# A four-stage graph network on eight cores: loads and weight splitting in smaller pieces, the last graph's weighted sums and final steps rewritten, issue orders and filler counts redone

## The chip, the cores and the metric

The kernel runs on all 8 cores of one Trainium2 chip. Each core works on its own 4 of the 32 graphs and exchanges nothing with the others. The metric is the device time in microseconds of the slowest core.

## What is computed

For each graph there are 256 nodes of 128 features, `x`, and a weighted adjacency matrix `adj` of 256 x 256. Four layers follow each other, each ended by a residual sum and a layer norm:

```python
x = _layernorm(x + _L0(x, adj, ...))   # gate*norm*(adj @ (x@theta*norm)) + (1-gate)*(x@W_h), elu
x = _layernorm(x + _L1(x, adj, ...))   # ((1+eps)*x + adj@x) -> relu(@W1+b1) @ W2 + b2
x = _layernorm(x + _L2(x, adj, ...))   # 1x1 conv, 17-tap conv; exp(-dist)*adj @ relu(x@w_msg); GRU of both
x = _layernorm(x + _L3(x, adj, ...))   # 8-head attention: q, k, v, edge bias, mask, softmax, @ W_o
```

In the attention each head has 16 features; the weights of a head are a 256 x 256 matrix, and a head's output is this matrix times the head's values, divided by the row sums.

## The kernel before, in words

A graph's 256 nodes are two tiles (T = 2) of 128 rows; each matrix of 128 x 256 is one operand. The kernel is written without a scheduler: every engine (`sync`, `gpsimd`, `scalar`, `vector`, `tensor`) has its list of calls, one call per step and graph, and an engine runs its list strictly in that order, waiting at the head of a step on semaphores for what the step reads or overwrites. So `front_exp(1)` is step `front_exp` of the core's graph 1, and what stands behind a waiting step on its engine waits too. The four layers of the four graphs are interleaved in these lists, so that TensorE has the convolutions of one graph while another is in its softmax.

The SP queue issues all loads at the start, in the order of the lists: per graph `adj`, `xT`, `x`, `adjT`, and between them the constants, which lie in one packed array: `w0` (front layer), `layer_const` (`w1`, `w2`, `wmsg`, `wv`, `wo` and two rows; 576 KB), `split_const` (960 KB) and `conv2` (1088 KB). The weights of `split_const` and `conv2` are used as a pair of rounded values: ScalarE writes the high part (`split_weights`, L413, one instruction over 1920 columns; `split_conv2`, L418, in four parts), VectorE (L806) or GpSimd (L317) the rest.

TensorE fills waits with `keep_busy(n)` (L1228): n multiplications of zeros, whose result nobody reads.

Layer 1 of a graph: `gin_aggregate` (L1273, L1275), `keep_hT` on ScalarE (L454), `gin_hidden` (L1283), `hidden` on ScalarE (L460), `gin_out` (L1290), the norm of graph n (VectorE L876, L811, L814; GpSimd `layer_norm(1, n)` L297, L299; VectorE L819), `turn_x2` (L1221). GpSimd also makes the root for the degree norm of layer 0, `degree_norm(g)`, from the sums that ScalarE's `degree(g)` (L424) makes, and ScalarE's `front_hom(g)` (L432) needs it.

Attention of a graph, per head h: `scores` (L1450, heads in pairs, four passes each), `shift` on VectorE (L998), `exponentials` on ScalarE (L558, two of 128 x 256), `turn_weights` (L1470, four transposes into a PSUM bank), `keep_turned` (L566 on ScalarE for even heads of the last graph, L1007 on VectorE for odd ones), and after four heads `weigh` (L1489): for these four at once the values with a column of ones, 32 columns a head, stand in the array and the 256 columns of the turned weights stream through. The result has the heads' features in its rows, so it is copied (`keep_sums`, L571), turned back (`turn_sums`, L1497), divided (L1013, L1015), turned (`turn_o`, L1221), copied (`keep_oT`, L575), multiplied by `wo` (`project`, L1507), summed and normed (`finish_sum`, `finish_norm`), and stored. All these steps take both tiles of the graph together; for the last graph nothing lies beside them.

```python
            def weigh(a, group):
                ...
                for k in range(T):
                    for h in heads:
                        rows = ROWS * (h % GH)
                        last = pe.matmul(att[rows:rows + ROWS, group * N:(group + 1) * N], v_one[:, k, h],
                                         weightsT[:, h, k * N:(k + 1) * N], start=k == 0, stop=k == T - 1)
```

In a profile each product of two f32 operands shows as two matmul rows with a weight load (PEld) each; a transpose shows as one.

Of the kernel before, what the change touches and what calls it, by code (L numbers as in the profile page):

```python
# [21 lines left out]
ALU = mybir.AluOpType  # L22
# [3 lines left out]
P = 128  # L26
# [3 lines left out]
N = 256  # L30
# [21 lines left out]
SPLIT_PARTS = [("conv1", D), ("wse", P), ("whh", 3 * D), ("wih", 6 * D), ("wq", HEADS * ROWS), ("wk", HEADS * ROWS)]  # L52
# [5 lines left out]
LAYER_START, SPLIT_START = START["w1"], START["conv1"]  # L58
SPLIT = TOTAL - SPLIT_START

SPLIT_COLUMNS = [slice(0, START["whh"] - SPLIT_START), slice(START["whh"] - SPLIT_START, START["wq"] - SPLIT_START),
                 slice(START["wq"] - SPLIT_START, SPLIT)]
# [6 lines left out]
def gnn_stack_kernel(nc, x, xT, adj, adjT, packed, conv2, out):  # L69
    ctx = ExitStack()  # L70
    with ctx:
# [137 lines left out]

        def turn_bank(a, h):  # L210
            return lb if a == BATCH - 1 and h % 2 else turned
# [5 lines left out]
        def kept(a, h):  # L217
# [7 lines left out]
            w0_hom w0_het front_const layer_const split_const conv2_loaded w_hi w_lo conv2_hi conv2_lo setup_dve setup_chain minus_half minus_we bn_var bn_rstd stored  # L225
# [23 lines left out]
        def _(sp):  # L249
# [35 lines left out]
            for g in range(BATCH):  # L285
# [3 lines left out]
            sp.wait_ge(ready["stored"], 16 * BATCH)  # L289

        @block.gpsimd
        def _(pool):
# [46 lines left out]

            def front_less1(g):  # L340
# [4 lines left out]
            def residual_bias(n):  # L345

                pool.wait_ge(ready["x1"], T * (n + 1))
                if n == 0:
                    pool.wait_ge(ready["layer_const"], 16)
                else:  # L350
                    pool.wait_ge(y_ready[1], n)
# [11 lines left out]
            batch_norm_roots()  # L363
            degree_norm(1)
            layer_norm(0, 0)
            front_less1(1)
            residual_bias(0)
            degree_norm(2)
            front_less1(2)
            layer_norm(0, 1)  # L370
            layer_norm(1, 0)
            split_conv2(0)
            split_conv2(1)
            degree_norm(3)
            front_less1(3)
            residual_bias(1)
            split_conv2(2)
            split_conv2(3)
            layer_norm(1, 1)
            layer_norm(0, 2)  # L380
            gru_sum(0)
            residual_bias(2)
            layer_norm(2, 0)
# [3 lines left out]
            layer_norm(2, 1)  # L387
            edge_bias(2, 6)
            edge_bias(2, 7)
            residual_bias(3)  # L390
            layer_norm(1, 3)
            gru_sum(2)
            layer_norm(2, 2)
            layer_norm(3, 0)
            edge_bias(3, 0)
            gru_sum(3)
            layer_norm(2, 3)
            edge_bias(3, 1)
# [1376 lines left out]
```

## Time and profile before

| | |
|---|---|
| time, median of 2 runs | 152.01 us (151.75 to 152.27) |
| the profiled execution: its own time | 153.38 us |
| its spans (first to last instruction), 8 cores | 149.6 to 151.6 us |
| PE busy, weight loads busy (slowest core) | 136.7 us (90%), 119.5 us (79%) |
| DVE, ACT, POOL busy | 114.8 us (76%), 107.1 us (71%), 53.7 us (35%) |
| bytes moved | 6.91 MB, nearly all in the first 25 us |

The page describes the slowest core of the one profiled execution, here core 6. The execution's own time is 1.8 us more than that core's span. Busy PE is not PE at its peak, since a matmul's row also holds its latency; the pace is read from starts of neighbouring rows.

### The profile page before, as it was taken

How to read it: one execution, taken by the hardware profiler on the slowest of the kernel's cores; microseconds unless marked ns; L12 is line 12 of the kernel's file. 1: busy time of each engine (PE TensorE's matmuls, PEld its weight loads, DVE VectorE, ACT ScalarE, POOL GpSimd, SP SyncE). 2: the span in 40 equal slices, each digit the busy share in tenths (PEclk: the TensorE clock that was granted, in tenths of full speed). 3: DMA queues.
4: the chain of work that ended last, by engine and by line, in shares of the span. 5: the costliest groups of instructions: out<-in, count | busy, mean ns of one | idle time of the engine just before them, and what ended most of it. 6: DMA issues, size and time to landing. Idle time of an engine off the chain costs nothing.

```text
span 151.6 us, 3290 instructions; the slowest of 8 cores (149.6 to 151.6 us)
## 1 busy us (share of the span) xinstructions
PE 136.7 (90%) x1111; PEld 119.5 (79%) x1111; DVE 114.8 (76%) x386; ACT 107.1 (71%) x252; POOL 53.7 (35%) x84
## 2 busy tenths in 40 slices
PE   6976999999999999999999999999999779888630
PEld 6965988898999988897997889999798566566320
DVE  5037286999889988898567777988798999998431
ACT  3233357895267588999896999998899897599110
POOL 0244317398614200042265002222041599950202
PEclk9996999999999999999999999999999999999975
DMA  2799994000000000000000000000010000100101
GB/s 76 222 280 322 312 290 131 2 2 4 0 0 0 0 4 0 2 2 4 0 0 4 0 2 0 6 0 0 4 35 0 0 0 0 41 0 2 38 1 35
DMA packets 5809, 6.91 MB, mean 46 GB/s; under 512 B 416, under 2 KB 5408, under 8 KB 5664
## 3 DMA queue, kind: packets, MB, share of 16 engines
q1 hardware_dynamic: 5792, 6.70, 14.6%
q8 instruction: 9, 0.15, 0.4%
q14 instruction: 8, 0.07, 0.1%
HBM read 6.18 MB, written 0.52 MB: 44 GB/s over the span
## 4 chain that ended last, share of the span: by engine, by line
PE 62%; DVE 10%; ACT 6%; issue 4%; POOL 1%; POOLq 1%; DVEq 0%; ACTq 0%
PE layer_bank_b L1328 15%; PE turn_bank L1470 7%; PE score_bank L1450 5%; PE att_bank L1489 5%; ACT weights L558 3%; PE layer_bank_a L1359 2%; PE node_bank L1290 2%; PE node_bank L1221 2%; DVE weights L998 2%; ACT weightsT L566 1%; DVE stats L811 1%; PE node_bank L1273 1%; PE node_bank L1283 1%; PE node_bank L1402 1%; PE layer_bank_a L1204 1%
## 5 line engine op out<-in xcount | busy, mean ns | idle before, releaser
L558 ACT ACTIVATE weights<-weights,lowest 128x256 f32<-128x256 f32 x64 | 28.1, 501 | 3.9 <-DVE lowest L998 3.9
L297 POOL TENSOR_SCALAR var_eps<-moments 128x2 f32<-128x2 f32 x16 | 4.7, 296 | 49.7 <-DVE moments L814 49.6
L1470 PE MATMUL turn_bank<-consts,weights 128*128 128x128 f32 x112 | 17.3, 278 | 2.7 <-ACT weightsT L566 2.2
L998 DVE CUSTOM_DVE_ANT_0 weights<-score_bank,mask 128x256 f32<-128x256 f32 x44 | 16.4, 419 | 4.0 <-PE score_bank L1450 2.4
L1470 PEld LDWEIGHTS turn_bank<-consts,weights 128*128 128x128 f32 x112 | 12.3, 141 | 5.3 <-issue 2.6
L550 ACT ACTIVATE score_bank<-adj_in,minus_we 128x512 f32<-128x512 f32 x22 | 15.0, 689 | 1.3 <-DVE k_lo L976 1.2
L1228 PE MATMUL layer_bank_c<-c_hi 128*128 128x256 f32 x78 | 12.9, 326 | 1.2 <-DVE c_hi L775 1.2
L566 ACT ACTIVATE weightsT<-turn_bank 128x512 f32<-128x512 f32 x20 | 11.8, 592 | 2.5 <-PE turn_bank L1470 2.4
L1228 PEld LDWEIGHTS layer_bank_c<-c_hi 128*128 128x128 f32 x78 | 11.8, 228 | 1.2 <-DVE c_hi L775 1.2
L299 POOL TENSOR_TENSOR rstd<-var_eps,minus_half 128x2 f32<-128x2 f32 x16 | 11.6, 727 | 1.3
L329 POOL TENSOR_TENSOR edge<-edge,mask 128x512 f32<-128x512 f32 x10 | 11.6, 1162 | 0.8
L326 POOL TENSOR_SCALAR edge<-adj_in,minus_we 128x512 f32<-128x512 f32 x10 | 6.9, 694 | 10.7 <-DVE mask L828 10.5
L1328 PE MATMUL layer_bank_b<-c_lo,conv_hi 128*128 128x256 f32 x68 | 9.6, 288 | 0.3 <-DVE c_lo L895 0.3
L1328 PE MATMUL layer_bank_b<-c_hi,conv_hi 128*128 128x256 f32 x68 | 9.8, 291 | 0.0
L1450 PE MATMUL score_bank<-k_hi,q_minus 32*128 32x256 f32 x56 | 8.7, 328 | 0.6 <-issue 0.5
L1328 PE MATMUL layer_bank_b<-c_hi,conv_lo 128*128 128x256 f32 x68 | 9.2, 284 | 0.0
L1328 PEld LDWEIGHTS layer_bank_b<-c_lo,conv_hi 128*128 128x128 f32 x68 | 8.6, 190 | 0.5 <-DVE c_lo L895 0.5
L1328 PEld LDWEIGHTS layer_bank_b<-c_hi,conv_hi 128*128 128x128 f32 x68 | 8.6, 189 | 0.4 <-issue 0.4
L1328 PEld LDWEIGHTS layer_bank_b<-c_hi,conv_lo 128*128 128x128 f32 x68 | 8.5, 189 | 0.0
L1489 PE MATMUL att_bank<-weightsT,v_one 128*32 128x256 f32 x128 | 8.4, 385 | 0.0
L1450 PEld LDWEIGHTS score_bank<-k_hi,q_minus 32*128 32x128 f32 x56 | 5.3, 182 | 3.6 <-issue 0.9
L358 POOL TENSOR_TENSOR n_plus_x<-nT,x2T 128x256 f32<-128x256 f32 x4 | 3.6, 912 | 11.9 <-ACT nT L517 11.9
(235 smaller groups left out, 394.7 us busy)
## 6 DMA issues: line engine op xcount, KB each, us to landing
weightsT<-in_conv SPq DMA_DIRECT2D x1, 1088.0 KB, 13.4
adj_in<-in_adj SPq DMA_DIRECT2D x4, 256.0 KB, 8.6
adjT_in<-in_adjT SPq DMA_DIRECT2D x4, 256.0 KB, 8.4
consts<-in_packed SPq DMA_DIRECT2D x1, 960.0 KB, 10.7
consts<-in_packed SPq DMA_DIRECT2D x1, 576.0 KB, 9.1
xT_in<-in_xT SPq DMA_DIRECT2D x4, 128.0 KB, 8.5
x_in<-in_x SPq DMA_DIRECT2D x4, 128.0 KB, 8.2
out<-result SPq DMA_DIRECT2D x4, 128.0 KB, 2.3
```

What stands on the lines that cost most here:

```text
L299: pool.tensor_tensor(dst, shifted, minus_half[:], ALU.pow).then_inc(dst_ready, 1)
L326: pool.tensor_scalar(edge[:, place], adj_in[:, a].rearrange("p t m -> p (t m)"), minus_we[:, h:h + 1], 1.0, ALU.mult, ALU.mult).then_inc(r ...
L329: pool.tensor_tensor(edge[:, place], edge[:, place], mask[:, a % 2], ALU.add).then_inc(ready["edge"], 1)
L550: act.activation(score_bank(a, h)[:], adj_in[:, a].rearrange("p t m -> p (t m)"), ACT.Copy, scale=minus_we[:, h:h + 1]).then_inc(ready["se ...
L558: act.activation(cols, cols, ACT.Exp, bias=lowest[:, h, t:t + 1], scale=-1.0).then_inc(ready["weight"], 1)
L566: act.activation(weightsT[:, h], turn_bank(a, h)[:], ACT.Copy).then_inc(ready["weightT_act"], 1)
L998: dve.tensor_tensor_reduce(out=weights[:, h % GH, cols], in0=score_bank(a, h)[:, cols], in1=bias[:, cols], scale=1.0, scalar=HUGE, op0=ALU ...
L1228: pe.matmul(lc[:, 0:N], c1_hi[:, 0:P], c1_hi[:, 0:N], start=True, stop=True)
L1328: last = pe.matmul(lb[:, 0:N], w[:, k * D:(k + 1) * D], c[:, k:k + N], start=w is conv2_hi and c is c1_hi and k == 0, stop=w is conv2_lo a ...
L1450: last = pe.matmul(score_bank(a, h)[:, t * N:(t + 1) * N], q_minus[rows, group, t * P:(t + 1) * P], k[rows, group], start=not seeded and k ...
L1470: last = pe.transpose(turn_bank(a, h)[:, k * N + t * P:k * N + (t + 1) * P], weights[:, h % GH, t * N + k * P:t * N + (k + 1) * P], const( ...
L1489: last = pe.matmul(att[rows:rows + ROWS, group * N:(group + 1) * N], v_one[:, k, h], weightsT[:, h, k * N:(k + 1) * N], start=k == 0, stop ...
```

## The change

- **Loads.** `layer_const` becomes `gin_const` (320 KB), `msg_const` (128 KB) and, with `wq` and `wk`, `head_const` (384 KB); `split_const` becomes `conv1_const` (128 KB), `gru_const` (576 KB) and part of `head_const`. `xT`, `adj`, `adjT` of a graph come before its `x`, and `conv2` comes before the GRU's weights. There are 24 loads instead of 21.
- **Splitting.** ScalarE's `split_weights` is three instructions of 256, 1152 and 512 columns instead of one of 1920, at three places.
- **Last graph.** `weigh(3, ·)`, `keep_sums(3)` and `turn_sums(3)` go. `last_weigh(h)` takes one head: the turned weights stand in the array, 128 columns at a time, and the head's 17 columns (16 values and the ones) stream; the result has nodes in its rows. The steps behind it (`last_turn_o`, `keep_last_oT`, `last_project_o`, `last_sum`, `last_norm`, `last_result`, and the store) go tile by tile, each tile with its own PSUM bank.
- **Order.** All five lists are reordered in places, and `keep_busy` goes from 18, 22, 21, 4, 7, 6 (78) to 20, 29, 10, 11, 3, 8, 5, 7, 2 (95).

```diff
-            load_graph(1)
-            load_consts(LAYER_START, SPLIT_START, "layer_const")
-            load_graph(2)
-            load_consts(SPLIT_START, TOTAL, "split_const")
+            load_adj(1)
+            load("xT", xT_in[:, 1], xT[1], 1)
+            load_adjT(1)
+            load_consts(START["w1"], START["wmsg"], "gin_const")
+            load_x(1)
+            load("xT", xT_in[:, 2], xT[2], 2)
+            load_adj(2)
+            load_consts(START["conv1"], START["whh"], "conv1_const")
+            load_consts(START["wmsg"], START["wv"], "msg_const")
+            load_adjT(2)
             sp.dma_start(conv2_w, conv2).then_inc(ready["conv2_loaded"], 16)
-            load_graph(3)
...
+            for t in range(T):
+
+                sp.wait_ge(ready["result"], T * (BATCH - 1) + t + 1)
+                sp.dma_start(out[BATCH - 1][t * P:(t + 1) * P], result[:, BATCH - 1, t]).then_inc(ready["stored"], 16)
...
-            def split_weights():
-                act.wait_ge(ready["split_const"], 16)
-                act.activation(w_hi[:], consts[:, SPLIT_START:], ACT.Copy).then_inc(ready["w_hi"], 1)
+            def split_weights(part):
+                act.wait_ge(ready[SPLIT_LOADS[part]], 16)
+                cols = SPLIT_COLUMNS[part]
+                act.activation(w_hi[:, cols], consts[:, SPLIT_START:][:, cols], ACT.Copy).then_inc(ready["w_hi"], 1)
...
+            def keep_last_oT(t):
+                act.wait_ge(ready["o_pT"], BATCH + t)
+                act.activation(oT_all[:, t * P:(t + 1) * P], last_turn[t][:, 0:P], ACT.Copy).then_inc(ready["oT_all"], 1)
...
+            def last_sum(t):
+                dve.wait_ge(ready["wo_p"], BATCH + t)
+                dve.tensor_tensor(y[3][:, t], last_project[t][:, 0:D], x3[:, (BATCH - 1) % 2, t], ALU.add).then_inc(y_ready[3], 1)
+                dve.wait_ge(y_ready[3], BATCH + t)
+                dve.bn_stats(stats[3][:, t], y[3][:, t]).then_inc(stats_ready[3], 1)
+                dve.wait_ge(stats_ready[3], T * (BATCH - 1) + t + 1)
+                dve.bn_aggr(moments[3][:, t], stats[3][:, t]).then_inc(moments_ready[3], 1)
...
+            def last_weigh(h):
+
+                if h == 0:
+                    pe.wait_ge(ready["v_one"], BATCH)
+                pe.wait_ge(*kept(BATCH - 1, h))
+                for t in range(T):
+                    for k in range(T):
+                        last = pe.matmul(node[:, t * N + h * ROWS:t * N + h * ROWS + HD + 1], weightsT[:, h, k * N + t * P:k * N + (t + 1) * P],
+                                         v_one[:, k, h, 0:HD + 1], start=k == 0, stop=k == T - 1)
+                if h == HEADS - 1:
+                    last.then_inc(ready["o_p"], 1)
+
+            def last_turn_o(t):
+                pe.wait_ge(ready["o"], BATCH + t)
+                pe.transpose(last_turn[t][:, 0:P], o[:, t], const("ident")).then_inc(ready["o_pT"], 1)
+
+            def last_project_o(t):
+                pe.wait_ge(ready["oT_all"], BATCH + t)
+                pe.matmul(last_project[t][:, 0:D], oT_all[:, t * P:(t + 1) * P], const("wo"), start=True, stop=True).then_inc(ready["wo_p"], 1)
...
-            keep_busy(18)
+            keep_busy(20)
             project_hom(0)
-            keep_busy(22)
+            keep_busy(29)
             project_het(0)
             front_aggregate(0)
+            keep_busy(10)
             project_het(1)
             project_hom(1)
-            keep_busy(21)
+            keep_busy(11)
             front_aggregate(1)
+            keep_busy(3)
             gin_aggregate(0)
```

TensorE's list at the start, before, from the first layer of graph 0 to the output product of its second layer (c_hi rows are fillers, L1246 and L1236 are layer 0's projections, L1257 its aggregation):

```order
L1228 MATMUL layer_bank_c<-c_hi 128x256 x22
L1246 MATMUL score_bank<-consts,xT_in 128x256 x2
L1257 MATMUL turn_bank<-hom_in,adjT_in 128x128 x4
L1246 MATMUL att_bank<-consts,xT_in 128x256 x2
L1236 MATMUL score_bank<-consts,xT_in 128x128 x2
L1228 MATMUL layer_bank_c<-c_hi 128x256 x21
L1257 MATMUL turn_bank<-hom_in,adjT_in 128x128 x4
L1273 MATMUL node_bank<-adjT_in,x 128x256 x2
L1275 MATMUL node_bank<-eye_eps,x 128x128 x2
L1228 MATMUL layer_bank_c<-c_hi 128x256 x4
L1283 MATMUL node_bank<-hT,consts 128x256 x2
```

The same place of the changed kernel (fillers are L1291 there):

```order
L1291 MATMUL layer_bank_c<-c_hi 128x256 x29
L1309 MATMUL score_bank<-consts,xT_in 128x256 x2
L1320 MATMUL turn_bank<-hom_in,adjT_in 128x128 x4
L1291 MATMUL layer_bank_c<-c_hi 128x256 x10
L1309 MATMUL att_bank<-consts,xT_in 128x256 x2
L1299 MATMUL score_bank<-consts,xT_in 128x128 x2
L1291 MATMUL layer_bank_c<-c_hi 128x256 x11
L1320 MATMUL turn_bank<-hom_in,adjT_in 128x128 x4
L1291 MATMUL layer_bank_c<-c_hi 128x256 x3
L1336 MATMUL node_bank<-adjT_in,x 128x256 x2
L1338 MATMUL node_bank<-eye_eps,x 128x128 x2
L1299 MATMUL score_bank<-consts,xT_in 128x128 x2
```

Seven fillers come in ahead of graph 0's projection, ten between graph 0's aggregation and graph 1's projection, ten go from ahead of graph 1's aggregation, and graph 2's projection stands where four fillers were.

ScalarE's list from graph 0's `hT` on, before (L424 are the degree sums of graph 2, L460 graph 0's `hidden`, L413 the weight splitting, L432 `front_hom(2)`):

```order
L454 ACTIVATE hT<-node_bank 128x256
L449 ACTIVATE mixed_exp<-mixed 128x256
L424 ACTIVATE adj_copy,deg<-adj_in 128x256 x2
L460 ACTIVATE hidT<-node_bank,consts 128x256 x2
L413 ACTIVATE w_hi<-consts 128x1920
L432 ACTIVATE hom_in<-score_bank,norm 128x128 x2
```

The same place of the changed kernel:

```order
L482 ACTIVATE hT<-node_bank 128x256
L477 ACTIVATE mixed_exp<-mixed 128x256
L488 ACTIVATE hidT<-node_bank,consts 128x256 x2
L452 ACTIVATE adj_copy,deg<-adj_in 128x256 x2
L460 ACTIVATE hom_in<-score_bank,norm 128x128 x2
L446 ACTIVATE conv_hi<-weightsT 128x512 x2
L441 ACTIVATE w_hi<-consts 128x256
```

Graph 2's degree sums now stand behind graph 0's `hidden`. GpSimd's list has in both kernels the order degree norm of graph 2, norm of layer 0 for graph 1, norm of layer 1 for graph 0.

TensorE's last rows before, from head 4 of the last graph on (L1470 turns a head's weights, L1489 is `weigh`):

```order
L1470 MATMUL turn_bank<-consts,weights 128x128 x4
L1470 MATMUL layer_bank_b<-consts,weights 128x128 x4
L1489 MATMUL att_bank<-weightsT,v_one 32x256 x16
L1497 MATMUL att_bank<-consts,oT 128x128 x4
L1221 MATMUL att_bank<-consts,o 128x128 x2
L1507 MATMUL att_bank<-consts,oT_all 128x128 x2
```

And of the changed kernel, from head 2 on (L1568 is `last_weigh`, four products a head; L1538 turns weights):

```order
L1568 MATMUL node_bank<-v_one,weightsT 128x17 x4
L1538 MATMUL layer_bank_b<-consts,weights 128x128 x4
L1568 MATMUL node_bank<-v_one,weightsT 128x17 x8
L1538 MATMUL turn_bank<-consts,weights 128x128 x4
L1538 MATMUL layer_bank_b<-consts,weights 128x128 x4
L1568 MATMUL node_bank<-v_one,weightsT 128x17 x12
L1575 MATMUL layer_bank_a<-consts,o 128x128
L1579 MATMUL score_bank<-consts,oT_all 128x128
L1575 MATMUL layer_bank_c<-consts,o 128x128
L1579 MATMUL score_bank<-consts,oT_all 128x128
```

The 16 products of `weigh` at the end have become 32 products spread over the stage, 12 of them behind the last turn; the turning back of the sums is gone, and the last four rows are two per tile.

## Rows read from the trace of the kernel before

**Rows 1.** Spans and granted clock per core: two of the eight.
```profile
core 5: 150.1 us, clock 0.988
core 6: 151.6 us, clock 0.969
```

**Rows 2.** Stretches of core 6: width, busy us of each engine, clock, DMA share, GB/s.
```profile
60.00:80.00 20.00, 20.00 (x177) 17.92 (x176) 15.55 (x60) 19.26 (x45) 6.34 (x11) 1.00 0.01 2
...
122.00:130.00 8.00, 7.27 (x75) 5.36 (x75) 7.64 (x21) 5.71 (x14) 7.40 (x11) 1.00 0.05 16
130.00:136.00 6.00, 5.40 (x58) 3.96 (x56) 5.65 (x28) 5.39 (x14) 4.67 (x5) 1.00 0.02 4
136.00:140.30 4.30, 3.58 (x34) 2.67 (x34) 3.76 (x16) 4.16 (x11) 0.19 (x1) 1.00 0.01 2
```

**Rows 3.** The same view, core 6, one stretch of 1 us.
```profile
13.00:14.00 1.00, 1.00 (x3) 0.82 (x3) 0.90 (x7) 0.29 (x2) 0.54 (x2) 0.50 1.11 314
```

**Rows 4.** Timeline, PE of core 6: start, duration, row, count, idle before.
```profile
12.71 2.05 PE L1246 MATMUL att_bank<-consts,xT_in 128*128 128x256 f32 x4 [2.33 <-DMA xT_in<-in_xT]
...
18.12 1.05 PE L1257 MATMUL turn_bank<-hom_in,adjT_in 128*128 128x128 f32 x8
```

**Rows 5.** Timeline, PE of core 0, the same stage and on.
```profile
5.91 3.21 PE L1228 MATMUL layer_bank_c<-c_hi 128*128 128x256 f32 x22
8.96 1.02 PE L1246 MATMUL score_bank<-consts,xT_in 128*128 128x256 f32 x4
...
11.09 1.10 PE L1246 MATMUL att_bank<-consts,xT_in 128*128 128x256 f32 x4 [0.22 <-DMA xT_in<-in_xT]
...
12.39 2.76 PE L1228 MATMUL layer_bank_c<-c_hi 128*128 128x256 f32 x21
15.65 1.13 PE L1257 MATMUL turn_bank<-hom_in,adjT_in 128*128 128x128 f32 x8 [0.50 <-issue]
...
20.98 1.16 PE L1290 MATMUL node_bank<-consts,hidT 128*128 128x128 f32 x8
...
25.28 0.44 PE L1221 MATMUL node_bank<-consts,x 128*128 128x128 f32 x2
```

**Rows 6.** Timeline, core 0: ScalarE's degree sums of graph 2, GpSimd's roots behind.
```profile
19.01 0.41 ACT L424 ACTIVATE adj_copy<-adj_in 128x256 bf16<-128x256 f32 x1
...
20.54 0.71 POOL L299 TENSOR_TENSOR norm<-deg_eps,minus_half 128x2 f32<-128x2 f32 x1
...
23.87 0.71 POOL L299 TENSOR_TENSOR rstd<-var_eps,minus_half 128x2 f32<-128x2 f32 x1
```

**Rows 7.** Weight loads by form, core 6: count, busy us, mean ns of one.
```profile
L1290 PEld LDWEIGHTS node_bank<-consts,hidT 128*128 128x128 f32 x32 | 3.9, 192 | 0.3 <-ACT hidT L460 0.3
L1489 PEld LDWEIGHTS att_bank<-weightsT,v_one 128*32 128x32 f32 x128 | 3.4, 109 | 2.6 <-issue 0.7
```

**Rows 8.** Pieces of the chain that ended last, core 6: start, us, what.
```profile
103.28 0.44 PE turn_bank L1470 x4
...
107.76 1.00 PE att_bank L1489 x16
108.76 0.67 PE score_bank L1450 x7
```

**Rows 9.** Timeline of the end, core 6.
```profile
129.27 0.21 PEld L1450 LDWEIGHTS score_bank<-k_hi,q_minus 32*128 32x128 f32 x2 [0.74 <-DVE q_minus L983]
...
140.20 2.02 PE L1489 MATMUL att_bank<-weightsT,v_one 128*32 128x256 f32 x32
...
142.27 0.60 ACT L571 ACTIVATE oT<-att_bank 128x512 f32<-128x512 f32 x1 [2.11 <-PE att_bank L1489]
...
143.62 0.26 DVE L1013 RECIPROCAL inv_sum<-att_bank 128x16 f32<-128x16 f32 x1 [1.85 <-PE att_bank L1497]
...
145.30 1.02 PE L1507 MATMUL att_bank<-consts,oT_all 128*128 128x128 f32 x4 [0.47 <-ACT oT_all L575]
...
148.73 0.60 DVE L819 TENSOR_SCALAR result<-y,moments,rstd 128x128 f32<-128x128 f32 x2 [1.15 <-POOL rstd L299]
```

More of the change, by code:

```diff
@@ L208, in freed @@
             return T * (HEADS * a + 2 * pair - (2 if a == BATCH - 1 else 0))
+        last_turn, last_project = (la, lc), (score[0], score[1])
         def turn_bank(a, h):
@@ L582, in _ @@
             front_gate(0)
+            degree(1)
             front_exp(0)
-            degree(1)
             front_hom(1)
@@ L705, in _ @@
             round_queries(2)
+            keep_turned(1, 5)
             seed(2, 1)
+            exponentials(1, 7)
             messages(3)
@@ L709, in _ @@
             keep_turned(1, 6)
-            exponentials(1, 7)
             round_nmpT(3)
+            exponentials(2, 0)
             seed(2, 2)
@@ L714, in _ @@
             reset_gate(3)
-            exponentials(2, 0)
             candidate(3)
@@ L732, in _ @@
             exponentials(2, 6)
+            round_queries(3)
             exponentials(2, 7)
-            round_queries(3)
             round_keys(3)
@@ L1174, in _ @@
             keep_turned(2, 5)
+            split_queries(3)
             finish_norm(1)
-            split_queries(3)
             split_keys(3)
@@ L1600, in _ @@
             conv2_lo_hi(2, 0)
+            weigh(0, 1)
             conv2_lo_hi(2, 1)
-            weigh(0, 1)
             values(1)
             scores(1, 0)
-            message(2)
+            distances(2)
             gin_aggregate(3)
-            distances(2)
             state_x(2)
-            turn_sums(0)
+            reset_x(2)
             gin_hidden(3)
             scores(1, 1)
-            reset_x(2)
+            near_sum(2)
+            gin_out(3)
             turn_weights(1, 0)
-            gin_out(3)
-            near_sum(2)
+            turn_sums(0)
+            gates_conv(2)
             turn_weights(1, 1)
-            gates_conv(2)
             gates_near(2)
             scores(1, 2)
+            turn_o(0)
             turn_x2(3)
+            update(2)
             turn_weights(1, 2)
-            turn_o(0)
-            update(2)
             embed(3)
@@ L1671, in _ @@
             weigh(2, 0)
+            values(3)
             turn_weights(2, 7)
@@ L1675, in _ @@
             weigh(2, 1)
-            values(3)
             turn_weights(3, 0)
+            scores(3, 2)
             turn_weights(3, 1)
-            scores(3, 2)
+            turn_sums(2)
+            scores(3, 3)
             turn_weights(3, 2)
-            turn_sums(2)
+            last_weigh(0)
+            turn_o(2)
             turn_weights(3, 3)
-            scores(3, 3)
-            turn_o(2)
+            last_weigh(1)
+            project(2)
             turn_weights(3, 4)
+            last_weigh(2)
             turn_weights(3, 5)
-            project(2)
+            last_weigh(3)
+            last_weigh(4)
             turn_weights(3, 6)
             turn_weights(3, 7)
-            weigh(3, 0)
-            weigh(3, 1)
-            turn_sums(3)
-            turn_o(3)
-            project(3)
+            last_weigh(5)
+            last_weigh(6)
+            last_weigh(7)
+            last_turn_o(0)
+            last_project_o(0)
+            last_turn_o(1)
+            last_project_o(1)
 def kernel(**inputs):
```

320 lines of the change are left out of this document (180 added, 140 removed).

## The prediction

> **What bounds the kernel now.** I read the cores first. Seven of the eight spans lie between 149.6 and 150.1 us, and the eighth, core 6, is 1.5 us behind the next [rows 1]. The timelines of the start say why. On core 6 the load of graph 1's `xT` landed late, TensorE stood idle for 2.33 us, and the granted clock was then 0.50 (the 1.2 GHz level) [rows 3]; the projection took 2.05 us [rows 4], where core 0 has 1.10 [rows 5], and graph 1's aggregation began at 18.12 instead of 15.65. So this profile carries a mishap of 1.5 us that other cores do not have. Outside its span the execution has 1.8 us. A quiet execution is 150.1 + 1.8 = 151.9 us, and that is where the median of 152.01 lies; the profiled 153.38 is 151.6 + 1.8. I make my sum on the quiet 151.9.
>
> Then the stretches. From 60 to 80 us PE is busy for all of 20.00 us and its weight loads for 17.92; ScalarE is at 19.26 and does not hold it up [rows 2]. It is the same from about 45 to 114 us, where neighbouring matmul rows start at their normal pace; the pieces of the chain there are TensorE's own [rows 8]. In this middle only TensorE's work counts, and the change leaves it alone but for order. Before 45 us a dependency chain between the engines sets the time, with fillers in the waits. From 122 to 130 us it is VectorE, 7.64 of 8 us. From 130 to 140.3 us ScalarE is busy 5.39 + 4.16 = 9.55 of 10.3 us with the last graph's softmax, TensorE's loads only 3.96 + 2.67 = 6.63: TensorE has room there, but not unlimited room [rows 2]. From 142.2 us on nothing overlaps: one short step after another until 149.33 us [rows 9], and a store.
>
> **Start, from core 0's rows.** The 22 fillers ahead of graph 0's projection end at 8.96. A filler costs 0.12 us (21 in 2.76, with 0.28 of latency) [rows 5]; seven more and two more at the very start, these at up to 0.2, are 1.2 us: 10.15. What before filled 8.96 to 11.09 less 0.22 of wait is 1.9 us of work: 12.05. Ten fillers, 1.25: 13.3; here they cover the gap in which core 6 lost its clock. The projections of graph 1 (11.09 to 12.39) take 1.3: 14.6. Eleven fillers, 1.35: 15.95, against 15.65 before: +0.3. Three more fillers: the next aggregation is +0.4 to +0.6, and from there to `gin_out(0)` (20.98) the chain of copies and products is the same; the fillers in it hide. I take +0.4.
>
> Behind it comes the step that I price highest here. Graph 2's degree sums started at 19.01, in a wait of ScalarE [rows 6]; now they stand behind graph 0's `hidden`, so at about 21.3. Sums (1.2) and root (0.95) end at 23.4; GpSimd's order then has graph 1's root and only third graph 0's, each about 0.95: 25.4, against 23.87 + 0.71 = 24.6 before [rows 6]. Graph 0's `turn_x2` moves from 25.28 [rows 5] to about 26.1: +0.8. Part of it comes back: the split in pieces frees ScalarE of one long instruction, the x2T remainder no longer waits behind `front_mix(2)` on VectorE, and `project_hom(3)` (0.45) leaves the space ahead of the convolution, though it is only moved behind. I book +0.5 at 45 us; the bounds are -1.0 (all waits of this stage vanish) and +1.5. As the middle is TensorE's own work, this passes on one to one.
>
> The loads are hidden: all bytes land by about 25 us in both orders and `conv2` is first read later. Their price is nothing as long as `xT` and `adjT` of a graph land before its step; if that cover is gone it is what core 6 shows, 2.3 us and the clock.
>
> **122 to 130 us.** `round_queries(3)` and `split_queries(3)` move ahead of one step each, and edge terms go earlier on GpSimd; `values(3)` (0.7) moves ahead of the last turn of graph 2. Scores of graph 3 waited 0.74 us for `q_minus` at 129.27 [rows 9]; I expect both moves to cancel. 0, bounds -0.8 and +0.5.
>
> **The last graph's sums.** No row shows a 128-column f32 load with 17 columns streaming. The nearest: a load of 128 columns takes 192 ns, one of 32 columns 109 [rows 7]; the difference, 83 ns for 96 columns, is 0.86 ns a column, so loads of 128 columns can follow each other every 0.11 us however short the stream is. A head has 4 products, 8 loads: 0.88 us, eight heads 7.0 us, for the 2.02 us of `weigh(3, ·)` [rows 9]. The lower bound is the pace of L1489's rows, 16 in 1.00 us [rows 8], 0.0625 a pair and 0.5 a head; the upper bound is no overlap at all, 0.192 a pair, 1.54 a head. I take 0.11, since it comes from the load itself, and pairs of 128 columns run there too (4 transposes in 0.44 [rows 8]).
>
> The Trainium skill, TensorE: Matmul & The Clock Gate, Back-to-back issue gap, has a stream of load and matmul pairs at about 81 ns each for 128 columns; by that a head would be an estimated 0.65 us and the eight 1.8 us less than mine. This trace's f32 pairs do not agree, at 110 ns and more.
>
> Now the stage as TensorE's list has it, from 129.3 us [rows 9]: scores of four heads together 0.73, `weigh(2, 1)` 1.00, two more score pairs 1.34, eight turns 3.5, the turning of graph 2's sums 0.44, its `turn_o` and `project` 0.65: 7.7 us. With 7.0 for the heads 14.7, and about 0.9 of waits (first exponentials, first copy): the division can start at 144.9, where it started at 143.62 [rows 9]. TensorE has become the bound of this stage: +1.3. Of this, the removed copy and turning back (142.2 to 143.6) are already counted. ScalarE alone would have let it start at about 141.9.
>
> The steps behind: 143.62 to 149.33 is 5.7 us. Tile by tile, with half the columns in each step, but two tiles through the same engines (the second turn waits behind the first product), I get 5.0: -0.7. The last product ran at half clock (1.02 us for four rows [rows 9]); with TensorE busy up to 144.9 that may go. The last store is 64 KB instead of 128: -0.15, bounds 0 and -0.3.
>
> Sum: 151.9 + 0.5 + 0 + 1.3 - 0.7 - 0.15 = 152.85 us. **Forecast 152.8 us**, no change that can be told.
>
> **Rivals.**
> - *Short pairs are cheap.* At 0.0625 a pair the stage needs 3.0 us less, ScalarE stays its bound (9.55 of 10.3 us speak for it), the division starts at 141.9, and the time is 152.85 - 3.0 = 149.9 us. For it: short streams; against it: the load rows.
> - *Between the two.* At some 0.08 a pair, 64 pairs cost 1.9 us less: 150.9 us. That is where the skill's rule of Back-to-back issue gap would put it, as far as its 81 ns go.
> - *The start gains.* If fillers and handovers fall so that graph 1's and 2's work closes the waits, -1.0 in place of +0.5: 151.3 us. For it: the mishap of core 6, which ten fillers now cover; against it: the count of nine fillers ahead of graph 0.
> - *The start loses more.* A late root for graph 0 drags both `turn_x2(0)` and the convolution, +1.5 to +2: 154.1 us.
> - *Slower.* The loads of `last_weigh` do not overlap their short matmuls: 0.192 a pair, 64 x 0.082 = 5.2 us more: 158 us. From 0.145 a pair on it decides (64 x 0.035 = 2.2 us more, 155.1). Against it: everywhere in this trace the loads run ahead.
>
> **How the numbers follow.** The measurement tells about 2% from no change, 3.0 us: faster is under 149.0, slower over 155.1. Chances: forecast 0.38, cheap pairs 0.12, between 0.13, start gains 0.16, start loses 0.13, slower 0.08. Under 149.0 lies only cheap pairs together with a gain at the start: 0.07. Over 155.1 lie the slower case and a part of the losing start: 0.11. Within 2%: 0.82. The range 149.6 to 155.2 leaves out about 0.1 at each end.
>
> **What would show it.** The chain of waits between 134 and 145 us should consist of TensorE rows; if ScalarE's exponentials fill it, my price of a pair is wrong. Sixty-four rows of `last_weigh` should start 0.11 us apart. The reciprocal should start 1.3 us later than before, counted from the first scores of graph 3, and the result end 5.0 us behind it. `gin_out(0)` at about 21.4 and `turn_x2(0)` at about 26.1 on a quiet core would confirm the start, and no core should show a clock of 0.50 between 10 and 16 us. Wrong it is, above all, if `turn_x2(0)` comes no later than 25.3, or the pairs are not 0.11.

## The result, and the profile after

The changed kernel takes **155.9 us** (median, 155.75 to 156.07) where the kernel before takes 152.2 beside it: ratio **1.022, 95% interval 1.019 to 1.026**. It is slower by 3.4 us in the means and 3.7 in the medians, where I forecast 152.8 with a range up to 155.2. The profiled execution took 155.67 us, 153.9 of it span. Medians and ratios here and below leave out the slow executions, those in which one die ran at a lower clock (one of 169.9 us here) or which lay more than 1.5% above the fastest of their kernel.

The cores come first again. One is 2.7 us behind seven that lie together; in [rows 1] the last was 1.5 behind:

```profile
core 0: 151.0 us, clock 0.970
core 1: 151.2 us, clock 0.967
core 2: 153.9 us, clock 0.955
core 3: 150.8 us, clock 0.972
...
core 5: 150.8 us, clock 0.971
```

Every execution that counts has this picture: one to five cores at about 154 us, the rest at about 151, and no core between. The page of core 2 (busy time; granted clock in 40 slices; chain by engine; loads and matmuls of `last_weigh`):

```profile
PE 144.0 (94%) x1156; PEld 129.8 (84%) x1156; DVE 113.3 (74%) x388; ACT 106.4 (69%) x254; POOL 55.4 (36%) x86
...
PEclk9999999999999999999999999999999999996555
...
PE 86%; DVE 6%; issue 3%; ACT 2%; POOLq 0%; POOL 0%; DVEq 0%; ACTq 0%
...
L1568 PEld LDWEIGHTS node_bank<-v_one,weightsT 128*128 128x128 f32 x64 | 10.0, 245 | 0.0
L1568 PE MATMUL node_bank<-v_one,weightsT 128*128 128x17 f32 x64 | 9.9, 298 | 0.0
```

The 64 pairs of load and matmul, which I had at 7.0 us, take 10, and three of the last four slices of the clock read 5. The stretches of the end, core 2 and then core 5 (columns as in [rows 2]; the clock is third from the right):

```profile
139.00:140.00 1.00, 1.00 (x11) 1.00 (x11) 0.79 (x5) 0.00 (x0) 0.05 (x1) 1.00 0.00 0
140.00:141.00 1.00, 1.00 (x8) 1.00 (x6) 0.00 (x0) 0.60 (x1) 0.88 (x2) 0.50 0.00 0
...
144.00:145.00 1.00, 1.00 (x7) 1.00 (x6) 0.00 (x0) 0.00 (x0) 0.00 (x0) 0.50 0.00 0
```

```profile
141.00:142.00 1.00, 1.00 (x11) 1.00 (x11) 0.27 (x2) 0.00 (x0) 0.00 (x0) 1.00 0.00 0
142.00:143.00 1.00, 0.91 (x6) 0.80 (x5) 0.05 (x1) 0.00 (x0) 0.00 (x0) 0.59 0.43 131
143.00:144.00 1.00, 0.41 (x1) 0.18 (x1) 0.69 (x3) 0.00 (x0) 0.00 (x0) 0.50 0.00 0
```

On core 2 PE's busy time is 1.00 in every microsecond, it waits for nothing, and yet the clock halves at 140.0, with the last 24 pairs still to come. On core 5 it halves at about 142, when they are nearly done. The chain of waits shows the price, core 2:

```profile
141.06 4.95 PE node_bank L1568 x24
...
146.03 0.27 DVE inv_sum L1059
...
147.51 0.80 PE score_bank L1579 x2
...
151.56 0.35 DVE result L1077
```

and core 5:

```profile
140.03 2.89 PE node_bank L1568 x24
...
142.95 0.27 DVE inv_sum L1059
...
144.43 0.79 PE score_bank L1579 x2
...
148.48 0.35 DVE result L1077
```

A pair is 0.21 us on core 2 (4.95 / 24) and 0.12 on core 5 (2.89 / 24). Both do the end at half clock: 5.9 us from the start of the reciprocal to the end of the last result.

The start of core 5, to be held beside [rows 5] (29 fillers, graph 0's projection, ten fillers; graph 1's aggregation; `gin_out(0)`; `turn_x2(0)`):

```profile
6.00 3.72 PE L1291 MATMUL layer_bank_c<-c_hi 128*128 128x256 f32 x29
9.56 1.02 PE L1309 MATMUL score_bank<-consts,xT_in 128*128 128x256 f32 x4
...
11.23 1.44 PE L1291 MATMUL layer_bank_c<-c_hi 128*128 128x256 f32 x10
...
15.12 1.05 PE L1320 MATMUL turn_bank<-hom_in,adjT_in 128*128 128x128 f32 x8
...
20.89 1.16 PE L1353 MATMUL node_bank<-consts,hidT 128*128 128x128 f32 x8
...
25.41 0.44 PE L1284 MATMUL node_bank<-consts,x 128*128 128x128 f32 x2
```

Core 2, the slowest, is 0.6 us behind core 5 at each of these:

```profile
10.15 1.02 PE L1309 MATMUL score_bank<-consts,xT_in 128*128 128x256 f32 x4
...
21.49 1.16 PE L1353 MATMUL node_bank<-consts,hidT 128*128 128x128 f32 x8
...
26.00 0.44 PE L1284 MATMUL node_bank<-consts,x 128*128 128x128 f32 x2
```

Across the eight cores the first scores of graph 3 start at 126.32 to 127.50 us, median 126.9, where before they start at 127.12 to 129.33, median 127.6. The start did not lose 0.5 us in this comparison: it gained 0.7 on the median core and 1.8 on the last one.

So the slowest core's sum, against the slowest quiet core of before (core 5: scores 128.14, reciprocal 142.42, last result 147.83): start -0.6 (127.50 against 128.14); from the scores to the reciprocal 18.5 us instead of 14.3, +4.25; the end 5.9 instead of 5.4, +0.5; what lies behind the last result 2.0 instead of 2.3, -0.3. Together +3.8, and 151.9 + 3.8 is the 155.7 of this execution.

### The profile page after: what moved, and what is told of

It reads as the page before. It is cut to its first block, busy times and chain, and to the rows that moved or that the text cites. A ratio compares the mean times of both kernels' runs of the same rounds, so it can differ in the third digit from the quotient of the medians.

```text
span 153.9 us, 3388 instructions; the slowest of 8 cores (150.8 to 153.9 us)
## 1 busy us (share of the span) xinstructions
PE 144.0 (94%) x1156; PEld 129.8 (84%) x1156; DVE 113.3 (74%) x388; ACT 106.4 (69%) x254; POOL 55.4 (36%) x86
## 3 DMA queue, kind: packets, MB, share of 16 engines
q1 hardware_dynamic: 6240, 6.70, 14.6%
## 4 chain that ended last, share of the span: by engine, by line
PE 86%; DVE 6%; issue 3%; ACT 2%; POOLq 0%; POOL 0%; DVEq 0%; ACTq 0%
PE layer_bank_b L1393 14%; PE layer_bank_c L1291 9%; PE turn_bank L1538 8%; PE score_bank L1518 6%; PE node_bank L1568 6%; PE att_bank L1557 3%; PE turn_bank L1320 2%; PE node_bank L1336 2%; PE layer_bank_a L1424 2%; PE node_bank L1353 2%; PE node_bank L1346 2%; PE node_bank L1284 2%; PE layer_bank_b L1538 2%; PE node_bank L1338 1%; PE score_bank L1299 1%
## 5 line engine op out<-in xcount | busy, mean ns | idle before, releaser
L316 POOL TENSOR_SCALAR var_eps<-moments 128x2 f32<-128x2 f32 x15 | 3.8, 256 | 46.1 <-DVE moments L848 45.8
L1538 PE MATMUL turn_bank<-consts,weights 128*128 128x128 f32 x112 | 17.2, 276 | 1.5 <-ACT weightsT L594 0.8
L1291 PE MATMUL layer_bank_c<-c_hi 128*128 128x256 f32 x95 | 16.0, 324 | 1.2 <-DVE c_hi L809 1.2
L1538 PEld LDWEIGHTS turn_bank<-consts,weights 128*128 128x128 f32 x112 | 12.5, 141 | 3.4 <-ACT weights L586 1.5
L1291 PEld LDWEIGHTS layer_bank_c<-c_hi 128*128 128x128 f32 x95 | 14.3, 223 | 1.3 <-DVE c_hi L809 1.2
L318 POOL TENSOR_TENSOR rstd<-var_eps,minus_half 128x2 f32<-128x2 f32 x15 | 10.7, 716 | 1.3
L1568 PEld LDWEIGHTS node_bank<-v_one,weightsT 128*128 128x128 f32 x64 | 10.0, 245 | 0.0
L1568 PE MATMUL node_bank<-v_one,weightsT 128*128 128x17 f32 x64 | 9.9, 298 | 0.0
L1393 PE MATMUL layer_bank_b<-c_hi,conv_lo 128*128 128x256 f32 x68 | 9.7, 288 | 0.0
L1393 PE MATMUL layer_bank_b<-c_hi,conv_hi 128*128 128x256 f32 x68 | 9.3, 288 | 0.0
L1043 DVE COPY weightsT<-turn_bank 128x512 f32<-128x512 f32 x8 | 5.5, 687 | 2.7 <-PE turn_bank L1538 2.5
```

The lines of the kernel that those rows point to most:

```text
L318: pool.tensor_tensor(dst, shifted, minus_half[:], ALU.pow).then_inc(dst_ready, 1)
L1291: pe.matmul(lc[:, 0:N], c1_hi[:, 0:P], c1_hi[:, 0:N], start=True, stop=True)
L1393: last = pe.matmul(lb[:, 0:N], w[:, k * D:(k + 1) * D], c[:, k:k + N], start=w is conv2_hi and c is c1_hi and k == 0, stop=w is conv2_lo a ...
L1538: last = pe.transpose(turn_bank(a, h)[:, k * N + t * P:k * N + (t + 1) * P], weights[:, h % GH, t * N + k * P:t * N + (k + 1) * P], const( ...
L1568: last = pe.matmul(node[:, t * N + h * ROWS:t * N + h * ROWS + HD + 1], weightsT[:, h, k * N + t * P:k * N + (t + 1) * P], v_one[:, k, h, ...
```

## Experiments

**Theory 1:** TensorE's clock falls because of the short streams of `last_weigh`, on the core whose graph 3 starts latest before the sums are done. **Rivals:** the new start and order cost the time; the tile-by-tile end does; the pairs are dear in themselves. Medians of the kernel before are those measured beside each group of runs, on the same chip.

**e1, the last graph as before; e2, only its sums as before.** Before 154.0 us on that chip.

```
-  last_weigh(0) ... last_weigh(7)
+  weigh(3, 0); weigh(3, 1); turn_sums(3)
e1 also: divide, turn_o, project, norm and the store for both tiles together
```

> The changed kernel with its last graph done as before: weigh(3, 0) and weigh(3, 1) after the last turn, one copy, turn_sums, divide, turn_o, project and norm for both tiles together, one store; loads, splits, fillers and the order of everything else as changed. Theory 1 (the 64 short products and what TensorE's clock does during them cost the 3.9 us): the granted clock stays 1.00 until the sums are done, the cores lie together again, about 150 us of span, and the time is 151.5 to 152.2 us. Rival (the start and the new order cost it): it stays at 155 to 156 us, and one core is 3 us behind the others as in the changed kernel.

> As the run before, but only the sums are taken as before (weigh, one copy, turn_sums); division, turn, product, sum, norm and store stay tile by tile as changed. Theory 1: the tile-by-tile end is worth 0.5 to 0.9 us when TensorE has been running wide products before it: 151.0 to 151.6 us. Rival (the tile-by-tile end itself is slow, since it took 5.9 us from reciprocal to last result in the changed kernel, as long as the old end): no gain over the run before, or a loss of some tenths.

e1 took 152.3 us (ratio 0.989, 0.983 to 0.995), e2 151.7 (0.986, 0.980 to 0.992). The loss is in the sums, and start and order are no cause of it. The new end is worth 0.6 us in the two medians; on cores that keep the clock at 1.00 up to its last product it takes 5.02 us from reciprocal to result (e2), the old one 5.41 (e1).

**e3, the new last graph on the kernel before.**

> The kernel before with only the last graph changed: last_weigh head by head, the end tile by tile, two stores for the last graph, and the places that these need in the lists of TensorE and ScalarE from graph 3's exponentials on; loads, splits and fillers of the start as before. Theory 1: the loss comes with it, 155.3 to 156.3 us, with one or more cores whose clock falls to 0.50 at about 140 us and whose last 24 rows take 0.21 us each. Rival (start and order): it stays near 152.5.

158.2 us (ratio 1.032, 1.022 to 1.042), where I expected 155.3 to 156.3: the loss came with it, and more of it than in the changed kernel. The start still lets cores fall behind here (first convolution at 30.9 to 34.3 us, 29.5 to 30.7 in the changed kernel), and the slowest core, 0, then loses the clock in the sums as well (chain of waits of the profiled execution, 160.5 us; the other three have a core at a clock of 0.934 to 0.945 too):

```profile
142.86 1.70 PE node_bank L1547 x16
...
145.88 4.95 PE node_bank L1547 x24
150.86 0.27 DVE inv_sum L1043
```

The second half of theory 1, that the core whose graph 3 starts latest is the one to lose the clock, does not hold here. Cores 6 and 7 start it at 128.17 and 128.75 us and take 19.4 us to the reciprocal; core 4 starts at 131.36 and takes 16.2. What decides it stays open.

**e4, wide streams over the same loads.** The decisive run: nothing but the width of what streams is altered (the heads of a group write over each other's sums).

```
-  last = pe.matmul(node[:, own head's 17 columns], weightsT[...], v_one[:, k, h, 0:HD + 1], ...)
+  last = pe.matmul(node[:, its group's 128 columns], weightsT[...], v_one[:, k, group * GH:(group + 1) * GH], ...)
```

> The changed kernel, but each product of last_weigh streams the 128 columns of its group of four heads instead of 17 of its own head, over the same 64 loads (the last graph's sums are overwritten by the last head of the group, so that graph's output is not the wanted one). Theory 1 (short streams under long loads let the clock fall): the rows still start about 0.11 us apart, because the load sets the pace, the clock stays 1.00 until the last of them on every core, reciprocal at about 143.0 us on all cores, no core 3 us behind: 152.2 to 153.0 us. Rival (the clock falls whatever is streamed, by the time or the number of loads): one core falls again at 140 us, 155 us or more. Rival (streams add to the loads): rows 0.15 us and more apart, 155 us at a clock of 1.00.

152.46 us (152.30 to 152.54), spans 149.4 to 150.6, no core behind. The page and core 4's stretches and chain:

```profile
PEclk9999999999999999999999999999999999999995
...
L1569 PEld LDWEIGHTS node_bank<-v_one,weightsT 128*128 128x128 f32 x64 | 7.5, 192 | 0.0
```

```profile
142.00:143.00 1.00, 1.00 (x11) 1.00 (x11) 0.11 (x1) 0.00 (x0) 0.00 (x0) 1.00 0.00 0
143.00:144.00 1.00, 0.55 (x5) 0.35 (x4) 0.38 (x2) 0.00 (x0) 0.00 (x0) 1.00 0.43 131
...
146.00:147.00 1.00, 0.37 (x2) 0.18 (x2) 0.80 (x4) 0.00 (x0) 0.54 (x2) 0.93 0.00 0
```

```profile
140.87 2.69 PE node_bank L1569 x24
143.58 0.27 DVE inv_sum L1059
...
144.92 0.50 PE score_bank L1580 x2
...
148.25 0.35 DVE result L1077
```

Seven and a half times the columns cost next to nothing: 2.69 / 24 = 0.112 us a pair, my 0.11; the table below has 0.2 us more for the whole stage than with 64 columns. A load is 192 ns in mean again, as in [rows 7], not 245. The end takes 5.0 us, its products 0.50 instead of 0.80. So 3.4 us lay in the width.

**e8 and e12, the dose, with right sums.** The extra columns lie to the right of the head's own and are written over by the later heads.

```
+  last = pe.matmul(node[:, t * N + h * ROWS:t * N + min(h + w, HEADS) * ROWS], weightsT[...],
+                   v_one[:, k, h:min(h + w, HEADS)], ...)          e8: w = 4 (128 columns), e12: w = 2 (64)
```

> The changed kernel, but the products of last_weigh stream from their own head's columns to three heads further, as far as there are any: 128 columns for heads 0 to 4, then 96, 64 and 32; what they write beyond their own head is written over by the later heads, so all sums are right. Theory 1: as with 128 columns throughout, 152.3 to 152.8 us, with the clock perhaps falling at the end of head 7, where 32 columns stream. Rival (only the last heads' streams count): the clock falls within the last 24 rows on some cores and the time is 153.5 to 155.5.

> The changed kernel, but each product of last_weigh streams 64 columns (its own head's 32 and the next head's 32, which that head then writes over; head 7 only 32) instead of 17. A dose between 17 (clock lost from 140 or 142 us on, 155.9 us) and 128 (kept to 145, 152.4). Theory 1 says only that it lies between: if 64 columns suffice, 152.3 to 152.7 us and all cores together; if not, 153 to 155.9 with some cores 3 us behind. The loads set the pace in either case: 0.11 to 0.12 us a pair at full clock.

152.35 us (152.11 to 152.51) and 152.28 (152.05 to 152.34). The last heads have fewer columns to their right: e8 streams 128 for heads 0 to 4, then 96, 64 and 32, e12 64 and for head 7 32. Core 1 of e12 (chain of waits):

```profile
140.46 2.61 PE node_bank L1568 x24
...
143.09 0.27 DVE inv_sum L1059
```

The same two stretches on all eight cores, in us:

| sums of the last graph | first scores to reciprocal | reciprocal to last result | time |
|---|---|---|---|
| 17 columns (changed) | 15.9 to 16.7, core 2 18.5 | 5.9 | 155.9 |
| 64 (e12) | 15.75 | 5.0 to 5.6 | 152.3 |
| 128, fewer at the end (e8) | 15.9 | 5.0 to 5.4 | 152.35 |
| 128 throughout (e4) | 15.97 | 5.0 | 152.5 |
| as before (e2) | 14.6 | 5.0 to 5.6 | 151.7 |

Sixty-four columns are enough here. One width for all heads between 17 and 64 was not tried.

**e13 and e14, which of the streams.** As e8 for heads 0 to 4 and 17 columns for the last three, and the reverse.

> The changed kernel; last_weigh streams 128 columns for heads 0 to 4 and 17 for heads 5 to 7 (the last 24 pairs). If it needs the whole run of 64 short streams for the clock to fall before the sums are done: clock 1.00 until the reciprocal at about 143, 152.3 to 152.8 us, cores together, and the fall at 143 to 145. If the last 24 alone do it: 153.5 to 156 us with the clock falling at 141 to 143.

> The changed kernel; last_weigh streams 17 columns for heads 0 to 4 and 128, 96, 64 and 32-column pieces as far as there are heads for heads 5 to 7. If the first 40 short pairs drop the clock on some core (at 140.0 in the changed kernel's slow core, before the last 24): the last wide rows then run at half clock, 0.21 us each, and the time is 155 us or more. If all 64 are needed: the clock stays, 152.3 to 152.8 us.

153.1 and 154.1 us, each between the two outcomes that I had set against each other: both halves count. In e13 the clock falls at 143 to 145, about when the reciprocal starts, and only the end is slow. In e14 cores 0, 1, 2, 4 and 7 lose it between 139 and 141 us, ahead of the wide rows, and get it back under them; spans 152.1 to 152.4, the other three 149.6 to 149.7. Those three take 15.74 us from the scores to the reciprocal, so 17-column pairs go at the pace of 64-column ones as long as the clock holds. Core 0 of e14:

```profile
139.00:140.00 1.00, 1.00 (x11) 1.00 (x11) 0.93 (x5) 0.16 (x1) 0.00 (x0) 1.00 0.00 0
140.00:141.00 1.00, 1.00 (x8) 1.00 (x7) 0.08 (x2) 0.48 (x1) 0.74 (x2) 0.58 0.00 0
...
143.00:144.00 1.00, 1.00 (x8) 1.00 (x8) 0.00 (x0) 0.00 (x0) 0.00 (x0) 0.71 0.42 128
144.00:145.00 1.00, 1.00 (x10) 0.95 (x9) 0.00 (x0) 0.00 (x0) 0.00 (x0) 1.00 0.01 3
```

**The start.** Theory 2: ten fillers cover graph 1's late `xT` and take the mishap of [rows 3] away. e7 moves ten of the 21 fillers of the kernel before ahead of graph 1's projection.

> The kernel before with one edit: of the 21 fillers behind graph 1's projection, ten move ahead of it, into the wait for that graph's xT. Theory 2 (the slower ones of the kernel before's executions are those in which a core's TensorE stood idle there and lost its clock, and the changed order's ten fillers cover it): no core shows 0.50 between 10 and 16 us, no core over 150.6 us, and the times lie together at 151.7 to 152.3, where the kernel before has some at 153 to 155. Rival (the new order of the loads or of the rest of the start covers it): the times scatter as before.

153.25 us against 153.1 before, ratio 1.00 (0.997 to 1.006), scattered as before (152.6 to 154.4): theory 2 fell. The slowest core of its profile (155.75 us) stood idle later, for graph 2's aggregation, whose `adjT` comes behind all the layer constants (timeline, core 2; the profile names no releaser, the load is my reading):

```profile
21.97 1.03 PE L1246 MATMUL score_bank<-consts,xT_in 128*128 128x256 f32 x4
25.95 1.97 PE L1257 MATMUL turn_bank<-hom_in,adjT_in 128*128 128x128 f32 x8 [2.95 <-issue]
```

Theory 3: the order of the loads is what removes the scatter. e10 is e1 with the loads issued as before, e11 is e1 with the fillers as before (18, 22, 21, 4, 7, 6).

> The changed kernel with the last graph as before (e1), and the loads issued in the order of the kernel before (graph 1, gin and msg constants, graph 2, all constants to be split, conv2, graph 3); fillers and the order of work as changed. Theory 3 (the scatter of the kernel before comes from loads that land late for what TensorE wants next, graph 1's xT or graph 2's adjT, and the changed order of the loads is what removes it): the times scatter, 152.3 to 154.5 us, some cores 1 to 4 us behind, with PE idle 2 to 3 us at 10 to 25 us and a clock under 1.00 behind it. Rival (fillers and order of work remove it): it stays at 152.1 to 152.4 like e1.

> The changed kernel with the last graph as before (e1), and the fillers of the start (and the place of graph 2's first projections) as in the kernel before: 18, 22, 21, 4, 7 and 6, none between graph 0's aggregation and graph 1's projection; loads as changed. Theory 3: no scatter, since the loads are in time: 151.8 to 152.5 us in all executions. Rival (fillers cover the waits): some executions 1.5 us and more above the others, with a core at clock 0.50 behind an idle PE at 10 to 13 us.

On one chip (before 153.0 us) e10 took 153.6 us (ratio 1.006, 1.003 to 1.010) and e11 151.5 (0.990, 0.987 to 0.994). The first convolution starts at 30.3 to 33.9 us in e10, 29.6 to 30.7 in e1, 29.3 to 30.5 in e11. Theory 3 stands. The added fillers cost little: graph 3's first scores start at 127.0 us on the median core of e1 and 126.6 of e11, but on two chips. Core 0 of e10, in PE's stretches, first idle and then at a lower clock:

```profile
25.00:30.00 5.00, 3.09 (x15) 2.23 (x14) 2.61 (x6) 3.85 (x10) 3.69 (x5) 0.95 0.14 49
30.00:35.00 5.00, 5.00 (x28) 4.71 (x28) 4.75 (x11) 3.47 (x7) 3.02 (x2) 0.71 0.00 0
```

**Better versions.** e5 and e6 sum heads 0 to 3 as before, behind the turn of head 5, and heads 4 to 7 directly, with 17 and with 128 columns; e9 sums all as before, in two halves in separate banks.

> The changed kernel, but the last graph's first four heads are summed as before (weigh(3, 0) in the list where last_weigh(3) stood, a copy, two transposes, all while the last heads are still in the softmax), and only heads 4 to 7 directly with 17-column streams: 32 short pairs instead of 64. TensorE's list gets 3.5 - 1.2 = 2.3 us shorter, so the last reciprocal should start at about 140.6 us where the clock holds (142.95 in the changed kernel). Theory 1 (the clock falls where short streams under long loads make up most of TensorE's work): fewer of them in a row, so most cores keep the clock until the sums are done: 150.3 to 151.3 us, at worst 152.5 when a core loses it in heads 6 and 7. Rival (the gain of the shorter list is lost because ScalarE's softmax is the bound): 151.5 us, as with all heads done as before and a tiled end.

> As the run before, but heads 4 to 7 stream 128 columns over each load (their own 32 and 96 more, whose results later heads write over or nobody reads). Theory 1: the pace stays at 0.11 us a pair, and the clock stays 1.00 on every core until the reciprocal; the end chain behind it also runs at full clock for its products: 150.2 to 150.9 us, cores within 1 us of each other. If narrow and wide streams make no difference here, both runs give the same time within 0.2 us.

> Candidate for the best version: the changed kernel with all heads of the last graph summed as before, but in two halves in separate banks: weigh(3, 0) right behind the turn of head 5, its copy on VectorE and its two transposes and its division while heads 6 and 7 are still on their way; then weigh(3, 1), a copy of half the size, two transposes, a division of half the size; the rest tile by tile. Against the run with whole old sums and tiled end (151.73 us, last reciprocal at 141.88) the last part is 0.2 (copy) + 0.2 (two turns fewer) + 0.2 (weigh(3, 0) no longer ahead of it) + 0.1 us shorter: reciprocal at about 141.1, 150.8 to 151.1 us. Rival (ScalarE or VectorE is delayed by the extra copy and division ahead of the last copy of a turned head): 151.5 us or more.

151.9, 151.3 and 151.4 us. e5 and e6 came out some 0.5 us above what I expected: from 136 us on TensorE's rows stand one behind the other, and the slowest core's reciprocal is at 142.4 and 142.6 us, not 140.6. In e5 the clock falls again at 142 to 144 us on six cores, and the slowest core's end takes 5.6 us, 4.9 in e6. In e9 the rival came true: VectorE reaches the last turned head only at 139.4 us (core 5), behind the extra copy at 137.9 and graph 2's sum, and with waits for TensorE there the clock fell at 141 to 144. e15 is e9 with the fillers of the start as before and 17 fillers in the waits of the end (`hold(bank, n)` is n multiplications of zeros; the wait for the bank is left out); e16 is e6 with the fillers as before.

```
+  turn_half(0); hold(la, 6); weigh(3, 1); hold(la, 3); turn_half(1)
+  hold(att, 4); last_turn_o(0); hold(att, 2); last_project_o(0)
+  last_turn_o(1); hold(att, 2); last_project_o(1)
```

> Candidate for the best version: old sums in two halves (e9, 151.44 us), the fillers of the start as before (e11: 0.7 us less), and 17 fillers in the waits of the end (6 before weigh(3, 1), 3 before its turning, 4 before the first tile's turn, 2 and 2 after), which hold TensorE's clock at 1.00: the last two products then take 0.50 instead of 0.80 us and the turns 0.34 instead of 0.46. Theory: 151.44 - 0.7 - 0.5 = 150.2 us. If the fillers come out longer than the waits that they stand in, 0.12 us each is added, 150.8.

> The version with heads 0 to 3 summed as before and heads 4 to 7 directly with 128-column streams (e6, 151.29 us) and the fillers of the start as before. If the start's 0.7 us and the last graph's gain add up: 150.5 to 150.8 us. If the 0.7 us is hidden or lost there: 151.3.

**e15 took 150.4 us** (150.34 to 150.55), ratio 0.982 (0.976 to 0.987) to the kernel before, the best of all; e16 150.8 (0.984, 0.979 to 0.990). In e15's slowest core PE's end is at full clock throughout:

```profile
141.00:143.00 2.00, 1.78 (x13) 1.23 (x12) 0.56 (x3) 0.42 (x2) 0.00 (x0) 1.00 0.22 66
143.00:145.00 2.00, 1.21 (x7) 0.81 (x7) 1.35 (x5) 0.28 (x1) 0.58 (x2) 1.00 0.00 0
```

**Control.** e17 is the changed kernel itself, e18 differs from it in two things, 64 columns and the fillers of before.

> The changed kernel unaltered, as a control beside the next run on the same chip. By its own measurement 155.9 us, 155.7 to 156.1, with one to five cores at about 154 us of span and a clock of 0.95, the others at 151. If it comes out under 154, the chip is a part of the cause after all.

> The changed kernel with the two causes mended in the smallest way: last_weigh streams 64 columns (its own and the next head's) instead of 17, and the start has the fillers of the kernel before (18, 22, 21, 4, 7, 6). 152.29 us (64 columns alone) less 0.7 (fillers) = 151.6 us; 4.3 us under the changed kernel. If the two do not add: 152.3.

The changed kernel takes 155.8 us on the chip of e13 to e16 too, with five cores at 154; e18 152.3. The 0.7 us that I expected from the fillers did not come: I had compared e11 and e1 from two chips, and their first convolutions (latest core) differ by only 0.2. On e18's slower cores the clock also fell a little ahead of the last products, so that the end took 5.3 to 5.7 us instead of the 5.0 of e12's slower cores.

## Why the prediction was wrong

- **What bounds it, and the base.** The base of 151.9 us held for the chip of the first measurement. That the 1.5 us of core 6 was a mishap in the start was right. That a quiet execution is the typical one held only there: on the later chips the kernel before has medians of 153.0 to 154.0, since some core falls behind in most executions, by late loads as e10 has it.
- **The step that failed: the clock in the last graph's sums.** I priced a pair by the load rows, at 1.00 of the clock, and wrote of the end "with TensorE busy up to 144.9 that may go". The load rows gave the pace rightly (0.112 in e4, 0.12 on core 5), and that TensorE becomes the bound was right: from the scores to the reciprocal e12, at full clock, takes 15.75 us on core 1, 1.45 more than the 14.3 of before, where I had 1.3. But busy rows did not hold the clock. The slowest core's pairs went at 0.21 us, +2.8 us from scores to reciprocal (18.5 against 15.75), and the end at 5.9 instead of 5.0, +0.9. In the forecast's terms: the sums +4.25 instead of +1.3, the end +0.5 instead of -0.7. The measured time lies between the 155.1 and the 158 us of the rival "Slower", but not by its cause: the loads overlapped in full.
- **The end.** 5.0 us tile by tile was right where the clock holds (e2, e4). Of the 0.7 us that I took off, 0.4 is the tiles (5.41 to 5.02); the other 0.3 of core 6's 5.7 was clock, as my remark on its last product had it.
- **The start.** The rows came as I had them on core 2: `project_het(0)` at 10.15, graph 1's aggregation at 15.71 (I had 15.95), `gin_out(0)` at 21.49 (21.4), `turn_x2(0)` at 26.00 (26.1), and no core has the clock at 0.50 between 10 and 16 us. On core 5 they are 0.6 us earlier, since its 29 fillers end at 9.56. But +0.5 had the wrong sign, because I added a difference from core 0's rows to the span of core 5. These two do not start alike: before, core 0 has graph 3's first scores at 127.12 and core 5 at 128.14. Core 2's 127.50 is 0.4 behind the one and 0.6 ahead of the other. The rival "the start gains" was right in its sign. And "the loads are hidden, their price is nothing" failed: e10 and e11 lie 2.0 us apart on one chip. They differ in the loads and in the fillers; by the 0.4 us of the first scores (e1 against e11) the order of the loads is worth an estimated 1.6 us there. My condition, "as long as `xT` and `adjT` of a graph land before its step", was the right one, and I did not follow it to graph 2.
- **122 to 130 us.** About 0, as booked: from the convolution's first rows to graph 3's first scores core 5 takes 98.9 us (28.02 to 126.93), 98.8 before (29.37 to 128.14). Behind the scores e1, with the old sums, takes 14.6 us where before takes 14.3. In e1 the chain there passes through a copy of graph 2's output on ScalarE (0.28 us, at 133.35 on core 2) that the old chain does not have; no run tests whether that is the 0.3.
- **Store.** -0.3 behind the last result instead of -0.15, within its bounds.

The Trainium skill, TensorE: Matmul & The Clock Gate, Back-to-back issue gap, has about 81 ns for a pair of 128 columns. The f32 pairs of e4 stand at 112 ns with 128 columns streaming, and the measurement decides.

## What to carry to other kernels

A price for a row holds at the clock of the row that it was read from: before a list of long loads with short streams is costed, ask what keeps the clock there, and add the case in which it halves. When a stream is shorter than its load, try it wider, with columns that a later product writes over: here 64 instead of 17 cost nothing that shows (15.75 us for the stage against 15.74), and 128 cost 0.2 us. And where dependent steps wait on loads in one queue, check each graph's turn in that queue, not only the first one that was seen late.

## Not expected of the hardware

- The granted clock fell from 1.00 to 0.50 (2.4 to 1.2 GHz) while PE's rows covered every microsecond, loads and matmuls both at 1.00 of the time. What PE had done before it was 17-column streams under 128-column loads, with the turns of the last heads between them; with 64 or 128 columns at the same pace it did not fall in the sums on any core.
- It came back while PE worked: on core 0 of e14 it rose to 1.00 between 143 and 144 us, under the wide rows.
- The loss is a cliff and not a slope. In e17 core 5 has its first scores of graph 3 at 126.96 us and its reciprocal at 143.06; core 7 at 127.15 and 146.15. In the two profiles of the changed kernel every core that starts at 127.15 or later has lost the clock before its last 24 pairs and reaches the reciprocal at 146, and every core up to 127.03 reaches it at 143. In e3 the starts do not sort the cores, so the start alone is not shown to be the cause.
